# A graph layer with a two-expert FFN: the expert weights requested only after the adjacency has landed

### Which function is being tuned?

```python
# x: 4096 x 128 f32, adj: 4096 x 4096 int32 of zeros and ones
a = adj.astype(x.dtype)                       # graph layer on layernorm(x)
x1 = a @ xn / jnp.sum(a, axis=1, keepdims=True)
x = x + jnp.concatenate([x1, xn], axis=1) @ weight + bias
# FFN on xn = layernorm(x): B=1, D=128, F=256, E=8 experts, the same two for all tokens
logits = jnp.mean(xn, axis=1) @ Wr + br       # softmax, scaled by load, softmax, top_k of 2, softmax
h = gelu(jnp.einsum('nd,edf->enf', xn, W1) + b1[:, None, :])
y = jnp.einsum('enf,efd->end', h, W2) + b2[:, None, :]
out = layer_norm(jnp.einsum('ne,end->nd', w_dense, y) + xn, gamma, beta)
x = x + out
# W1: 8 x 128 x 256, W2: 8 x 256 x 128, b2: 8 x 128, all f32
```

### What does the change do?

SyncE waits for the four transfers of the last adjacency tile before it issues W1, W2 and b2. Each of the three has a semaphore of its own, and VectorE waits for each where it first reads it.

```diff
-        late_in = sem("late_in")
+        w1_in = sem("w1_in")
+        w2_in = sem("w2_in")
+        b2_in = sem("b2_in")
@@ SyncE @@
+            for q in range(Q):
+                sp.wait_ge(adj_in[LAST % SLOTS][q], 16 * (T // SLOTS))
             sp.wait_ge(turned, 4 * (T - SLOTS + 2))
             sp.dma_start(w1_all.rearrange("d (e f) -> d e f", e=E), W1.rearrange("e d f -> d e f"))\
-              .then_inc(late_in, 16)
-            sp.dma_start(w2_all, W2.rearrange("e (c f) d -> f (e c) d", c=NC)).then_inc(late_in, 16)
+              .then_inc(w1_in, 16)
+            sp.dma_start(w2_all, W2.rearrange("e (c f) d -> f (e c) d", c=NC)).then_inc(w2_in, 16)
             sp.wait_ge(turned, 4 * (T - SLOTS + 3))
-            sp.dma_start(b2_all, b2.rearrange("e d -> (e d)").partition_broadcast(P)).then_inc(late_in, 16)
+            sp.dma_start(b2_all, b2.rearrange("e d -> (e d)").partition_broadcast(P)).then_inc(b2_in, 16)
@@ VectorE, ahead of the copy of W1 @@
-            dve.wait_ge(late_in, 48)
+            dve.wait_ge(w1_in, 16)
@@ VectorE, ahead of w2_sel @@
+            dve.wait_ge(w2_in, 16)
@@ VectorE, ahead of b2_sel @@
+            dve.wait_ge(b2_in, 16)
```

### What does the profiler show before the change?

The page is one execution under the profiler, slowest core; times in us unless marked ns, Lnnn a source line. Parts: engine busy times, 40 slices in busy tenths (PEclk is TensorE's granted clock), DMA queues, the critical chain, the costliest instruction groups (busy, mean ns, idle before and its releaser), DMA issues.

```text
span 261.6 us, 4580 instructions
## 1 busy us (share of the span) xinstructions
PE 210.0 (80%) x1547; PEld 177.2 (68%) x1547; DVE 193.5 (74%) x639; ACT 45.6 (17%) x96; POOL 154.7 (59%) x300
## 2 busy tenths in 40 slices
PE   1385963899999999999997875547875999999970
PEld 0364752688888878787886664435763899999970
DVE  0389999258999999999998675457776077777783
ACT  1133652000001010100101000000024724444400
POOL 8799999257898788797896311111320344444431
PEclk9999899599999999999999999988997799999996
DMA  7999999999999999999999999996000001111111
GB/s 170 249 219 210 209 203 210 209 209 210 210 209 209 210 208 209 210 208 210 209 210 208 210 236 235 270 258 122 0 0 0 3 16 47 43 40 43 41 46 54
DMA packets 27591, 41.01 MB, mean 157 GB/s; under 512 B 2720, under 2 KB 10544, under 8 KB 27568
## 3 DMA queue, kind: packets, MB, share of 16 engines
q0 software_dynamic: 18432, 33.56, 68.8%
q1 hardware_dynamic: 7776, 5.98, 8.2%
q10 hardware_dynamic: 1360, 1.18, 1.8%
HBM read 72.17 MB, written 2.10 MB: 284 GB/s over the span
## 4 chain that ended last, share of the span: by engine, by line
PE 36%; DVE 31%; DMA 21%; issue 6%; POOL 1%; DVEq 1%; ACTq 1%; POOLq 0%; ACT 0%
PE bank L631 16%; DMA adj<-in_adj_dram 16%; DVE adj_t L414 14%; PE bank L692 10%; DMA x_res<-in_x_dram 6%; PE bank L680 3%; DVE y_parts L422 3%; PE bank L681 3%; PE bank L682 3%; DVE x_res L424 3%; DVE x_res L437 2%; DVE x_res L442 1%; DVE bn L377 1%; DVE xn_lo L463 1%; DVE xs L458 1%
## 5 line engine op out<-in xcount | busy, mean ns | idle before, releaser
L631 PE MATMUL bank<-y_parts,adj_t 128*128 128x257 f16 x1024 | 124.0, 280 | 21.5 <-DVE adj_t L414 16.9
L631 PEld LDWEIGHTS bank<-y_parts,adj_t 128*128 128x128 f16 x1024 | 100.7, 100 | 42.5 <-DVE adj_t L414 21.6
L414 DVE STREAM_TRANSPOSE adj_t<-adj 128x512 uint32<-128x512 uint32 x128 | 82.8, 685 | 15.3 <-DMA adj<-in_adj_dram 15.3
L297 POOL DMA_DIRECT2D adj<-in_adj_dram x128 | 70.9, 566 | 1.0 <-issue 0.5
L335 POOL TENSOR_TENSOR var<-mv,eps_const 128x1 f32<-128x1 f32 x32 | 6.1, 191 | 55.3 <-DVE mv L453 55.3
L692 PEld LDWEIGHTS bank<-adj,adj_t 128*128 128x128 f32 x256 | 30.6, 192 | 1.1
L692 PE MATMUL bank<-adj,adj_t 128*128 128x128 f32 x256 | 30.7, 275 | 0.0
L247 ACT ACTIVATE xn_hi<-bank 128x512 fp32r<-128x512 f32 x7 | 4.2, 598 | 142.9 <-PE bank L640 142.9
L279 ACT ACTIVATE adj_t<-bank,b_sel 128x512 f32<-128x512 f32 x32 | 22.0, 689 | 27.0 <-PE bank L682 27.0
L613 PE MATMUL bank<-wg,xs 128*128 128x256 f32 x64 | 18.7, 443 | 7.9 <-DVE x_res L424 4.7
L613 PEld LDWEIGHTS bank<-wg,xs 128*128 128x128 f32 x64 | 13.4, 221 | 11.4 <-issue 5.4
(11 more groups left out here) (95 smaller groups left out, 207.7 us busy)
## 6 DMA issues: line engine op xcount, KB each, us to landing
adj<-in_adj_dram POOLq DMA_DIRECT2D x128, 256.0 KB, 19.3
out_dram<-adj SPq DMA_DIRECT2D x32, 64.0 KB
x_res<-in_x_dram SPq DMA_DIRECT2D x4, 256.0 KB, 6.1
x_res<-in_x_dram ACTq DMA_DIRECT2D x4, 256.0 KB, 10.2
adj<-in_L_ffn_W_dram SPq DMA_DIRECT2D x1, 1024.0 KB, 17.6
adj<-in_L_ffn_b_dram SPq DMA_DIRECT2D x1, 512.0 KB, 22.6
wg<-in_L_gnn_weight_dram ACTq DMA_DIRECT2D x1, 128.0 KB, 3.9
bg_all<-in_L_gnn_bias_dram SPq DMA_DIRECT2D x1, 64.0 KB, 11.6
```

Source lines behind the costliest of these rows:

```text
L297: pool.dma_start(adj_16[s][L * q:L * q + L, :, :], adj_v[i // 2, i % 2, q]).then_inc(adj_in[s][q], 16)
L414: dve.transpose(adj_t[i % 4][:, :, m * L:m * L + L, :].rearrange("p b r e -> p b (r e)").bitcast(U32), adj_16[i % SLOTS][:, m, :].bitcast( ...
L631: mm = pe.matmul(p_agg[i % 4], adj_t[i % 4][:, t // 2, :, t % 2], y_parts[:, t, :], start=(t == 0), stop=(t == T - 1))
```

### How long did it take before?

| | before |
|---|---|
| time, median of 3 runs | 262.53 us (261.2 to 265.19) |
| profiled execution, its own time | 263.39 us |
| its span in the profile | 261.6 us |
| granted TensorE clock, mean | 0.952 |
| busy: TensorE, VectorE, GpSimd, ScalarE | 210.0, 193.5, 154.7, 45.6 us |
| chain that ended last, by engine | PE 36%, DVE 31%, DMA 21% |

### What was predicted before the run?

Where the change acts, the adjacency's transfers were taken to bound the kernel; 262.5 us less 9 us for the earlier last tile, with the tail unchanged, gave 253.5 us, between 250.5 and 257.5.

### What happened to the run time?

Change in run time: -2.8%.

| | before | after |
|---|---|---|
| time, median | 261.87 us (260.08 to 265.19, 4 runs) | 255.11 us (253.82 to 258.25, 4 runs) |
| ratio to before | 1 | 0.972, 95% interval 0.967 to 0.978 |
| profiled execution: time, span | 263.39 us, 261.6 us | 255.09 us, 253.3 us |
| last tile taken up by VectorE | 182.80 us | 175.63 us |
| from there to the end of the span | 78.8 us | 77.7 us |

The change made the kernel 2.8% faster by this ratio, 6.8 us by the medians. In the two profiled executions 8.3 us lie between the spans: 7.2 us ahead of the last tile, 1.1 us behind it.

A forecast was written before the change was run, and what follows sets the result against it.

The forecast's parts named there:

- The byte balance: Adjacency stream, slices 23 to 27: 7.33 MB less 2.62 MB of tables leaves 4.71 MB, 22.5 us at 209 GB/s.
- the 9 us: End of the adjacency stream: without the tables it ends at about 173 us, not 182.5; last tile some 9 us earlier.
- The deadline: Behind the last tile: W1 lands at about 7 us, the others by 13, before W1 is read at 15.9.
- The other outcome that it named: Tables alone on one queue: only 100 GB/s, W1 after 26 us, 10 us come back, about 264 us; no separate chance.
- The tail: From the last tile to the end of the kernel: stays as it is, at 79 us.

### Why was the prediction right, and where it was 2 us off?

**Main cause, shown.** Before the change, W1, W2 and b2 (2.62 MB) were moved while the adjacency still streamed, and the time that the DMA engines gave to the tables was missing to the adjacency, on which everything behind waits. Issued late, they left the last tile 7.2 us earlier (175.63 instead of 182.80 us). With the late issue and the old single semaphore the kernel took 254.6 us; with the early issue and the new semaphores 261.6, 7.0 us more and not to be told from the kernel before on that chip (260.4 us, ratio 1.002, interval 0.998 to 1.007). In the profiles of these two runs the last tile came at 176.02 and 182.40 us, and the five tiles from tile 26 to the last took 25.67 and 32.86 us: 7.2 us apart, so the 7.2 does not hang on the profiles of before and after alone. Putting W1 alone or W2 alone back into the stretch delayed the last five tiles by 3.4 or 3.0 us, all three by 7.5.

**The engines' time is moved, not saved.** This is the view by stretches (us of each engine and count, granted clock, mean DMA share, GB/s), after the change, while the tables move alone, and before it, while they share:

```profile
178.00:185.00 7.00, 4.94 (x43) 4.18 (x44) 4.40 (x18) 0.69 (x2) 2.97 (x8) 1.00 1.05 333
```

```profile
150.40:179.00 28.60, 18.23 (x144) 14.58 (x142) 16.05 (x43) 0.69 (x2) 4.65 (x12) 0.94 1.11 246
```

Alone the tables move at 333 GB/s, at which 2.62 MB take 7.9 us; in the adjacency's stretch they cost it 7.5 us. So the price is about the same in both places, and the change pays because behind the last tile there are 16 us until W1 is read in which no other transfer runs. The DMA share, the mean busy share of the 16 DMA engines, is full in both rows (1.05 and 1.11), although SyncE issues the tables and GpSimd the adjacency. The Trainium skill, "DMA: Bandwidth & Descriptors", section "Issuing engines are not separate DMA queues", says that transfers run on the same 16 DMA engines and interleave, whichever engine issued them; the two rows agree. A full busy share does not tell whether the engines themselves or the memory behind them set the rate; no run here separates the two.

**The byte balance held.** The prediction took the tables' 2.62 MB off the bytes moved from 150.4 us on and had 4.71 MB left for the adjacency, at 209 GB/s until about 173 us. After the change the adjacency did run at 209 GB/s until 171 us.

**The step that was mis-sized is the 9 us that this was said to bring; it brought 7.2.** The forecast of 253.5 us lay 1.6 us below the measured 255.1: it took 9 us from 262.5, where the medians differ by 6.8. The 173 us was an end at full rate, and it was set against a landing, 182.5 us. The stream does not end at full rate. The last two columns of these rows are the DMA share and GB/s. After the change:

```profile
171.00:173.00 2.00, 1.32 (x12) 0.95 (x10) 1.90 (x6) 0.00 (x0) 0.00 (x0) 1.00 0.87 161
173.00:176.00 3.00, 2.55 (x23) 2.24 (x24) 2.20 (x7) 0.00 (x0) 1.16 (x3) 1.00 0.16 31
```

and before it:

```profile
179.00:181.00 2.00, 0.27 (x3) 0.03 (x1) 1.90 (x6) 0.00 (x0) 0.00 (x0) 1.00 0.67 125
181.00:183.00 2.00, 1.87 (x17) 1.65 (x18) 1.71 (x7) 0.00 (x0) 0.87 (x3) 1.00 0.10 20
```

After 171 us there are 161 x 2 + 31 x 3 = 415 KB left, 2.0 us at full rate; they take until 175.6, 2.6 us longer. Before, 290 KB were left at 179 us, 1.4 us at full rate, and the landing came at 182.8, 2.4 us longer. Both kernels pay this ragged end, so most of it drops out of the difference; the forecast had it on one side only. With it, 173 + 2.6 = 175.6 us and a gain of 7.2. The ragged end is not a constant. Worked out in the same way, it was 2.2 us with the early issue and separate semaphores (255 KB left at 179 us, landing at 182.40) and 4.0 us with W1 alone early (211 KB left at 175 us, landing at 179.96). So the delay put down to one table is known to about 1 us only. Why the end is ragged stays open.

**The deadline held.** The prediction had W1 landed about 7 us after the last tile, W2 and b2 by 13, against a reading of W1 at 15.9. They landed at 5.8, 9.3 and 10.6 us, and W1 was read at 16.1. The other outcome that it named, 100 GB/s for the tables alone and W1 too late, did not come: they moved at 333 GB/s. As all three were in place before W1 was read, the separate semaphores had no wait to shorten.

**The tail was to stay at 79 us; it measured 78.8 and 77.7.** What differs is TensorE's granted clock in the first FFN products. Before, the engine had idled for 3.1 us ahead of them, and they began at 1.2 GHz (0.50, the first number of the last three):

```profile
199.00:205.00 6.00, 5.39 (x13) 4.26 (x14) 2.69 (x12) 2.78 (x5) 2.55 (x2) 0.50 0.00 0
```

After, where it had idled for 1.9 us, and in the run with the late issue and one semaphore, where it had idled for 0.8, the clock was higher over that stage (0.79 and 0.94):

```profile
192.00:200.00 8.00, 7.39 (x27) 6.01 (x28) 2.68 (x12) 5.50 (x10) 2.56 (x2) 0.79 0.01 2
```

```profile
192.00:199.00 7.00, 6.16 (x29) 4.89 (x28) 2.98 (x12) 6.01 (x10) 2.59 (x2) 0.94 0.01 2
```

From the copy of W1 to the second product (L692 before) it takes 9.3 us before, 8.0 after and 6.5 with one semaphore; from there to the end all three take 53.6 us. Whether the change has a part in this is open. The time from the last tile to the end was 78.8 and 78.7 us in the two profiles with all tables early and 76.0 to 77.7 in the four with at least one late. But the kernel before alone varies as widely: on one chip its span was 257.9 us at a mean clock of 0.966 and 261.4 at 0.952, and both profiles with all tables early had 0.952. So 1.1 us of the 8.3 between the two profiles is not put down to the late issue. The late issue accounts for 7.2 us in the profiles; the medians differ by 6.8, and on the other runs' chip, with the late issue as the only edit, by 5.8 (260.4 and 254.6).

### What carries over to other kernels?

When a stream of transfers sets the end of a stage, move every byte that is not needed yet out of it, if behind the stream there is a stretch without transfers before the first use: here 16 us for 7.9 us of tables. Price it by the time that those bytes take when they move alone: 2.62 MB at 333 GB/s make 7.9 us, and the measured delay was 7.5. At the adjacency's own 209 GB/s they would make 12.5, which the delay does not bear out. Compare landing with landing: here the stream ended 2.2 to 4.0 us after its bytes divided by its full rate. Separate semaphores matter only where one transfer is still on its way when another is read.

### What did the runs show of the hardware that was not expected?

- The end of the adjacency's stream is ragged: after the change the DMA share fell from 1.12 at 169 us to 0.16 over 173 to 176 us, while the last tile was waited for.
- Issued early alone, W2 in rows of 512 bytes delayed the last five tiles by 3.0 us and W1 in rows of 1 KB by 3.4, for equal bytes. The Trainium skill, "DMA: Bandwidth & Descriptors", section "Specifications", gives 512 bytes as the least transfer for the full rate; the two runs agree.
- At an equally full DMA share the adjacency, cast from int32 to fp16 on its way, was written at 209 GB/s (share 1.12) and the tables, moved as they are, at 333 (1.05).
- SyncE's issue of b2 took 12.78 us before, behind W1 and W2 that shared the engines with the adjacency, and 4.05 us after.
